# New order of look-ups, gathers and statistics for two experts, and another way of turning the rows of the other two

### What does this kernel compute?

```python
def reference(x, ctx_512, W0, ..., gate_up_proj, down_proj):
    x = x + _L0_xattn_ref(ctx_512, _layernorm(x, axis=-1), W0, ...)
    x = x + _L0_ffn_ref(_layernorm(x, axis=-1), gate_up_proj, down_proj)
    return x

def _L0_ffn_ref(x, gate_up_proj, down_proj):      # row n goes to expert n % 4
    x4 = x.reshape(B, G, E, H)
    gu = jnp.einsum('bgeh,ehd->bged', x4, gate_up_proj)
    gate, up = (gu[..., :I], gu[..., I:])
    inter = jax.nn.silu(gate) * up
    out = jnp.einsum('bgei,eih->bgeh', inter, down_proj)
    return out.reshape(B, N, H)
```

### What was edited?

Two parts. In the first, the lists of GpSimd, VectorE and TensorE for experts one and two get another order: some look-ups and gathers of GpSimd go behind others, the inverse of (1, 0) stands ahead of the gather (1, 2), VectorE does moments, `first_inner(2)` and the normalizations of expert two sooner, and `turned_low(0, 3)` and `r_low(7)` later. TensorE's list keeps its order, less the turns named below and some waits.

In the second, the tiles of experts three and four (e = 2, 3) are no longer turned by TensorE. VectorE transposes 32x32 blocks (`block_xn`), SyncE moves the blocks to their places with 16 transfers for each expert (`move_xn`), ScalarE and VectorE make HI and LO from that copy (`moved_xn`, `moved_low`). The columns then stand with the inner tiles first, and `silu_of` and `inner` put them back.

```diff
-        sb("raw_before", [P, BEFORE_WIDE])
+        sb("raw_before_acts", [P, B * E * D])
+        acts_raw = sb("acts_raw", [P, 2, KC, 2, D])
...
+        blocks = sb("blocks", [P, D // Q, B, Q])
...
+            def move_xn(e):
+                if e == 2:
+                    sp.wait_ge(y_done, E * B)
+                else:
+                    sp.wait_ge(up_done, 2 * KC)
+                sp.wait_ge(xn_blocked, B * (e - 1))
+                for i in range(P // Q):
+                    for q in range(P // Q):
+                        src = blocks[Q * i:Q * (i + 1), :, :, :].rearrange("r (k q) b t -> r k q (b t)", q=P // Q)
+                        sp.dma_start(acts_raw[Q * q:Q * (q + 1), (e - 1) % 2, :, LO, i * P:(i + 1) * P],
+                                     src[:, :, q, :]).then_inc(xn_moved[e - 2], 16)
...
             again_w()
+            move_xn(2)
             load_r(18)
...
             load_r(16)
+            move_xn(3)
             store_out(1, 0)
...
-            gather(1, 1)
-            gather(0, 1)
             follow(2, 0)
             x2_inverse(0, 1)
             follow(2, 1)
-            follow(0, 3)
             gather(2, 0)
-            gather(0, 2)
-            follow(1, 2)
+            gather(1, 1)
+            gather(0, 1)
             r_low(4)
             x2_inverse(0, 2)
             follow(3, 0)
             follow(3, 1)
             gather(3, 0)
-            follow(1, 3)
             gather(3, 1)
             gather(2, 1)
             x2_inverse(0, 3)
+            follow(0, 3)
+            follow(1, 2)
+            gather(0, 2)
+            follow(1, 3)
+            x2_inverse(1, 0)
             gather(1, 2)
             follow(2, 2)
-            x2_inverse(1, 0)
+            x2_inverse(1, 2)
             follow(2, 3)
             follow(3, 2)
-            x2_inverse(1, 2)
...
+            x2_inverse(3, 2)
             r_low(13)
             r_low(14)
             r_low(16)
             r_low(17)
-            x2_inverse(3, 2)
...
+            def moved_xn(e, k):
+                act.wait_ge(xn_moved[e - 2], 16 * 16)
+                nc.scalar.copy(xnT[:, (e - 1) % 2, k, HI, :], acts_raw[:, (e - 1) % 2, k, LO, :]).then_inc(xnT_hi, 1)
...
-                nc.scalar.activation(sil[:, c, :], bank[GATE_BANK[n]][:, :], ACT.Silu).then_inc(silu_made, 1)
+                gated, dst = bank[GATE_BANK[n]][:, :], sil[:, c, :]
+                if e >= 2:
+                    gated = gated.rearrange("p (i b t) -> p b i t", b=B, t=Q)
+                    dst = dst.rearrange("p (b i t) -> p b i t", b=B, t=Q)
+                nc.scalar.activation(dst, gated, ACT.Silu).then_inc(silu_made, 1)
...
             silu_of(1, 3)
+            moved_xn(2, 0)
+            moved_xn(2, 1)
+            moved_xn(2, 2)
+            moved_xn(2, 3)
             inner_high(1, 3)
...
+            def block_xn(e, b):
+                dve.wait_ge(xn_made, B * e + b + 1)
+                if e == 2:
+                    dve.wait_ge(up_done, B)
+                else:
+                    dve.wait_ge(xn_moved[0], 16 * 16)
+                nc.vector.transpose(blocks[:, :, b, :], xn[:, b, :].rearrange("p (j t) -> p j t", t=Q))\
+                    .then_inc(xn_blocked, 1)
+
+            def moved_low(e, k):
+                dve.wait_ge(xnT_hi, B * e + k + 1)
+                nc.vector.tensor_tensor(xnT[:, (e - 1) % 2, k, LO, :], acts_raw[:, (e - 1) % 2, k, LO, :],
+                                        xnT[:, (e - 1) % 2, k, HI, :].bitcast(F32), ALU.subtract).then_inc(xnT_lo, 1)
...
             first_inner(1)
-            r_low(7)
             x2_stats(0, 3)
             x2_moments(0, 3)
             x2_stats(1, 0)
             x2_stats(1, 1)
             normalize(0, 3)
+            x2_moments(1, 0)
+            x2_moments(1, 1)
             first_inner_low(1)
-            x2_moments(1, 0)
-            turned_low(0, 3)
             x2_stats(1, 2)
-            x2_moments(1, 1)
             x2_stats(1, 3)
             x2_moments(1, 2)
+            x2_moments(1, 3)
+            first_inner(2)
             normalize(1, 0)
+            turned_low(0, 3)
             normalize(1, 1)
             output(0, 0)
-            x2_moments(1, 3)
+            normalize(1, 2)
+            normalize(1, 3)
+            r_low(7)
             x2_stats(2, 0)
             x2_moments(2, 0)
-            first_inner(2)
-            normalize(1, 2)
-            normalize(1, 3)
             x2_stats(2, 1)
             turned_low(1, 0)
...
             normalize(2, 0)
+            block_xn(2, 0)
             x2_stats(2, 3)
             x2_moments(2, 2)
             inner(1, 0)
             normalize(2, 1)
+            block_xn(2, 1)
             first_inner_low(3)
             x2_moments(2, 3)
+            normalize(2, 2)
+            block_xn(2, 2)
+            normalize(2, 3)
+            block_xn(2, 3)
...
             inner_low(1, 2)
-            inner(1, 3)
-            normalize(3, 0)
+            moved_low(2, 0)
+            moved_low(2, 1)
+            moved_low(2, 2)
+            moved_low(2, 3)
+            normalize(3, 1)
             inner_low(1, 3)
-            turned_low(2, 3)
-            normalize(3, 1)
+            block_xn(3, 0)
+            block_xn(3, 1)
+            normalize(3, 2)
+            block_xn(3, 2)
+            normalize(3, 3)
+            block_xn(3, 3)
...
-            turn_xn(2, 0)
             pe.wait_ge(first_in_lo, 3)
             first_down(2)
```

More of the change, by code:

```diff
@@ L34 @@
 HEXP = 4
+Q = 32
 YB = 3
@@ L474, in build @@
         first.close()
+        again = ExitStack()
+        sb = sb_in(again)
+        sb("again_before", [P, BEFORE_CTX + 4 * KC * P + 2 * D])
+        blocks = sb("blocks", [P, D // Q, B, Q])
+        again.close()
         gsb = sb_in(stack)
@@ L513, in build @@
         Y_BANK = (7, 0, 2, 3, 5, 1, 2, 3, 7, 5, 0, 1, 2, 6, 5, 0)
-        XN_BANK = (4, 3, 3, 3, 2, 5, 3, 4, 4, 5, 1, 2, 6, 4, 3, 0)
+        XN_BANK = (4, 3, 3, 3, 2, 5, 3, 4)
         GATE_BANK = (4, 7, 5, 6, 2, 5, 2, 3, 3, 2, 7, 4, 6, 3, 3, 7)
@@ L563, in build @@
         xn_turned = sem("xn_turned")
+        xn_blocked = sem("xn_blocked")
+        xn_moved = [sem(f"xn_moved{e}") for e in range(2, E)]
         xnT_hi = sem("xnT_hi")
@@ L992, in turned_xn @@
                 else:
[L993 to L998, removed]
+                    act.wait_ge(y_done, E * (B - 1))
                     nc.scalar.copy(xnT[:, (e - 1) % 2, :, HI, b * P:(b + 1) * P], turned).then_inc(xnT_hi, 1)
+            def moved_xn(e, k):
+                act.wait_ge(xn_moved[e - 2], 16 * 16)
+                nc.scalar.copy(xnT[:, (e - 1) % 2, k, HI, :], acts_raw[:, (e - 1) % 2, k, LO, :]).then_inc(xnT_hi, 1)
             def first_silu(b):
@@ L1169, in _ @@
             r_high(10)
-            turned_xn(2, 0)
             inner_high(1, 0)
@@ L1176, in _ @@
             inner_high(1, 1)
-            turned_xn(2, 1)
-            turned_xn(2, 2)
             inner_high(1, 2)
-            turned_xn(2, 3)
             silu_of(1, 3)
+            moved_xn(2, 0)
+            moved_xn(2, 1)
+            moved_xn(2, 2)
+            moved_xn(2, 3)
             inner_high(1, 3)
@@ L1185, in _ @@
             r_high(15)
-            turned_xn(3, 0)
             r_high(16)
@@ L1190, in _ @@
             silu_of(2, 1)
-            turned_xn(3, 1)
             inner_high(2, 0)
-            turned_xn(3, 2)
-            turned_xn(3, 3)
+            moved_xn(3, 0)
+            moved_xn(3, 1)
+            moved_xn(3, 2)
+            moved_xn(3, 3)
             r_high(18)
@@ L1296, in normalize @@
                 dve.wait_ge(rstd_made, b + 1 if e == 0 else B + 2 * (e - 1) + b // 2 + 1)
-                if e > 0:
+                if e == 3:
+                    dve.wait_ge(xn_blocked, b + 1)
+                elif e > 0:
                     dve.wait_ge(xn_turned, B * (e - 1) + b + 1)
@@ L1326, in inner @@
                 dve.wait_ge(up_done, n + 1)
-                nc.vector.tensor_tensor(sil[:, c, :], bank[UP_BANK[n]][:, :], sil[:, c, :], ALU.mult)\
+                dst = sil[:, c, :]
+                wide_up = bank[UP_BANK[n]][:, :]
+                if e >= 2:
+                    dst = dst.rearrange("p (b i t) -> p b i t", b=B, t=Q)
+                    wide_up = wide_up.rearrange("p (i b t) -> p b i t", b=B, t=Q)
+                nc.vector.tensor_tensor(dst, wide_up, dst, ALU.mult)\
                     .then_inc(in_made, 1)
@@ L1553, in _ @@
             inner(1, 1)
-            normalize(2, 2)
             small_maxima()
@@ L1557, in _ @@
             x2_stats(3, 1)
-            normalize(2, 3)
-            turned_low(2, 0)
             x2_moments(3, 1)
@@ L1562, in _ @@
             r_low(11)
-            turned_low(2, 1)
             x2_stats(3, 2)
-            turned_low(2, 2)
             inner_low(1, 0)
+            inner_low(1, 1)
+            inner(1, 2)
             x2_stats(3, 3)
-            inner_low(1, 1)
             x2_moments(3, 2)
-            inner(1, 2)
+            inner(1, 3)
```

(54 more changed lines are left out.)

### What did one profiled run look like?

The page is one execution under the profiler, slowest core; times in us unless marked ns, Lnnn a source line. Parts: engine busy times, 40 slices in busy tenths (PEclk is TensorE's granted clock), DMA queues, the critical chain, the costliest instruction groups (busy, mean ns, idle before and its releaser), DMA issues.

```text
span 209.8 us, 2742 instructions
## 1 busy us (share of the span) xinstructions
PE 202.8 (97%) x890; PEld 159.2 (76%) x890; DVE 148.4 (71%) x298; ACT 99.8 (48%) x157; POOL 104.8 (50%) x82
## 2 busy tenths in 40 slices
PE   7999999999999999889999999999999999999992
PEld 3468677786888788678888888888888888888881
DVE  0599999989799664899867988863575652832733
ACT  3899999969856453123180323641553420132100
POOL 2000599676866678785769270648041035238300
PEclk9999999999999999999999999999999999999999
DMA  6999949365784904929999189752514754530106
GB/s 209 404 420 413 420 87 289 54 187 185 114 199 88 243 1 62 131 60 251 312 294 296 19 244 355 285 204 86 191 73 102 303 116 184 124 130 0 50 0 206
DMA packets 15201, 38.77 MB, mean 185 GB/s; under 512 B 2768, under 2 KB 2768, under 8 KB 14160
## 3 DMA queue, kind: packets, MB, share of 16 engines
q1 hardware_dynamic: 11936, 34.10, 47.3%
q0 software_dynamic: 2816, 4.20, 13.4%
q10 hardware_dynamic: 432, 0.27, 0.5%
HBM read 30.16 MB, written 8.40 MB: 184 GB/s over the span
## 4 chain that ended last, share of the span: by engine, by line
PE 85%; DMA 7%; DVE 3%; POOL 2%; issue 2%; ACT 0%; POOLq 0%; DVEq 0%
PE bank L1713 31%; PE bank L1649 21%; PE bank L1727 16%; PE bank L1641 7%; DMA f_table<-f_row 3%; PE bank L1700 3%; PE bank L1674 3%; PE bank L1663 3%; DMA x_sb<-y_table,ff_row 2%; PE bank L1753 2%; DMA ff_row<-f_table,f_row 2%; DVE x2stat L1286 1%; POOL x_sb L832 1%; DVE x_sb L1340 1%; PE bank L1689 1%
## 5 line engine op out<-in xcount | busy, mean ns | idle before, releaser
L1713 PE MATMUL bank<-acts,ring 128*128 128x512 f32 x288 | 67.8, 391 | 0.0
L1713 PEld LDWEIGHTS bank<-acts,ring 128*128 128x128 f32 x288 | 53.7, 188 | 11.0
L1649 PE MATMUL bank<-wide,acts 128*128 128x512 f32 x192 | 48.1, 405 | 0.0
L807 POOL TENSOR_TENSOR ring<-ring_raw,ring 128x1024 fp32r<-128x1024 f32 x13 | 32.5, 2509 | 28.4 <-ACT ring L938 19.4
L1649 PEld LDWEIGHTS bank<-wide,acts 128*128 128x128 f32 x192 | 35.7, 188 | 11.0 <-issue 3.2
L1727 PE MATMUL bank<-ring,wide 128*128 128x512 f32 x144 | 34.1, 391 | 0.0
L832 POOL DMA_INDIRECT x_sb<-y_table,ff_row x16 | 27.0, 1686 | 12.5 <-DMA y_table<-val 3.8
L1727 PEld LDWEIGHTS bank<-ring,wide 128*128 128x128 f32 x144 | 26.8, 188 | 5.5
L938 ACT CAST ring<-ring_raw 128x1024 fp32r<-128x1024 f32 x24 | 25.0, 1052 | 7.3 <-DMA ring_raw<-in_gate_up_t 5.3
L1674 PE MATMUL bank<-ring,first_xnT 128*128 128x512 f32 x96 | 23.4, 394 | 0.0
L813 POOL TENSOR_TENSOR acts<-hexp,acts 128x512 fp32r<-128x512 f32 x8 | 10.9, 1443 | 20.9 <-ACT acts L962 20.9
(11 more groups left out here) (85 smaller groups left out, 236.3 us busy)
## 6 DMA issues: line engine op xcount, KB each, us to landing
ring_raw<-in_gate_up_t SPq DMA_DIRECT2D x16, 512.0 KB, 6.2
x_sb<-in_x SPq DMA_DIRECT2D x4, 1024.0 KB, 12.8
ring_raw<-in_down_t SPq DMA_DIRECT2D x8, 512.0 KB, 6.8
y_table<-val SPq DMA_DIRECT2D x16, 256.0 KB, 4.8
out<-x_sb SPq DMA_DIRECT2D x16, 256.0 KB, 4.0
val<-in_x SPq DMA_DIRECT2D x4, 1024.0 KB
ctxT<-in_ctx_t SPq DMA_DIRECT2D x4, 256.0 KB, 6.0
wide_raw<-in_W_t SPq DMA_DIRECT2D x2, 512.0 KB, 6.3
```

The costliest lines, as they stand in the source:

```text
L807: nc.gpsimd.tensor_tensor(ring[:, r % RING, LO, :], ring_raw[:, r % RING, LO, :], ring[:, r % RING, HI, :].bitcast(F32), ALU.subtract).the ...
L1649: last = nc.tensor.matmul(bank[Y_BANK[n]][:, :], hT[:, b % 2, c, w, t * P:(t + 1) * P], W1p[:, c, v, :], start=False, stop=(c == KC - 1 an ...
L1713: last = nc.tensor.matmul(bank[(UP_BANK if half else GATE_BANK)[KC * e + c]][:, :], ring[:, r % RING, w, col:col + P], xnT[:, (e - 1) % 2, ...
```

### What were the times without the change?

| | before |
|---|---|
| median of 3 runs | 212.16 us (211.45 to 213.34) |
| the profiled execution | 211.72 us, span 209.8 us |
| PE busy | 202.8 us (97%) |
| DVE, ACT, POOL busy | 148.4, 99.8, 104.8 us |
| chain that ended last | PE 85%, DMA 7%, DVE 3%, POOL 2% |
| PE busy, 10 to 60 us, 60 to 110 us | 49.95 and 48.38 of 50 us |
| PE busy, each 10 us from 110 to 200 us | 10.00 |
| DVE busy, 110 to 120, 120 to 130, 130 to 140 us | 8.47, 8.28, 8.51 of 10 us |
| granted TensorE clock | 1.00, 0.99 in the last 10 us |

### What was predicted before the run?

TensorE was taken as the bound: +3.4 us from the new order and -3.5 us from removed transposes gave -0.1 us on 212.16 us, so 212.0 us, no change. Range 209.4 to 215.0 us.

### Faster or slower?

Slower: a run takes 1.9% more time than it did.

| | before | after |
|---|---|---|
| median (range) | 212.75 us (211.45 to 213.49, 4 runs) | 216.8 us (216.55 to 220.78, 4 runs) |
| ratio of the times | 1 | 1.0193, 95% interval 1.0121 to 1.0266 |
| profiled execution, span | 211.72 us, 209.8 us | 217.03 us, 215.2 us |
| PE busy | 202.8 us | 202.1 us |
| DVE busy | 148.4 us | 159.6 us |

What follows compares the result with a forecast made beforehand.

Steps and rivals of the forecast that it cites:

- TensorE's queue is the bound: Whole kernel: TensorE works 48.4 of 50 us up to 110 us, then without pause to 205 us, so it sets the end.
- The inverse of expert two's first pair comes later, the fourth gate waits 3.1 us for the split behind it: Expert one's fourth gate: inverse at 90.2 instead of 88.99 us, split at 92.2 us, so 3.1 us of new TensorE wait.
- The sum was closed at expert two's first gate: Expert two's first gate: moves from 97.79 to about 101.2 us, 3.4 us later, taken as the order's whole cost.
- The new order costs 3.4 us: Lists for experts one and two: new wait, later second inverse and added rounding pass, less small waits removed, cost 3.4 us.
- The clock was counted at full speed throughout: Whole kernel: the forecast has no term for a lower TensorE clock, only work and waits.
- Eight groups of transposes at 0.44 us give 3.5 us: Experts three and four: removing eight groups of four TensorE transposes, 0.44 us each, takes 3.5 us off the bound engine.
- the way to the slower side: Expert two's last down projections: blocks and copies stand ahead on VectorE, TensorE waits 3 us, kernel takes 215.0 us.
- The blocks are ready long before they are wanted: Expert three: blocks ready by about 115 us, in place by about 130 us, wanted at 138 us; counted as nothing.

### Why was the prediction wrong?

The prediction was no change: 212.0 us, with 3.4 us lost by the new order of the lists and 3.5 us won by the blocks that replace TensorE's transposes. The kernel took 216.8 us against 212.75 us.

**The main cause** is GpSimd's new list. With GpSimd's list alone put back, the changed kernel took 210.33 us, faster than the kernel before (212.48 us beside it, ratio 0.991). With VectorE's list put back and GpSimd's new it took 217.74 us (ratio 1.021). The new order of both lists without the blocks took 215.72 us, and the blocks without the new order 209.82 us, both beside 211.73 us.

GpSimd fetches rows in two steps, a look-up and a gather, and both need tables that land in DRAM. The new list puts two look-ups and a gather behind the last of these tables, 4.5 us of work (86.32 to 90.81 us), and one more look-up, already behind it, further back. In the stretch in which the engine waits for the tables it works less. Busy times of PE, PEld (TensorE's weight loads), DVE, ACT and POOL from 54 to 76 us, then the granted clock, the DMA engines' share and GB/s, before and after (POOL: 16.16 and 11.60 of 22 us; 12.25 us with the new order alone, in an execution that started as before):

```profile
54.00:76.00 22.00, 21.70 (x101) 17.69 (x101) 17.82 (x37) 11.75 (x17) 16.16 (x13) 1.00 0.64 140
54.00:76.00 22.00, 22.00 (x100) 17.85 (x100) 19.65 (x38) 13.97 (x21) 11.60 (x10) 1.00 0.66 144
```

So the look-up for batch two of expert three began at 94.66 us instead of 86.93 us, its gather at 102.02 us instead of 93.15 us, and VectorE had the rows at 107.70 us instead of 100.46 us. The last split of expert one, which stands behind them in VectorE's list, began at 117.02 us instead of 108.10 us. The list was put back as a whole; which of its calls matters most wasn't tested.

Point by point:

- *TensorE's queue is the bound.* Right. It is busy for 202.1 of 215.2 us, and the losses are waits and slow stretches of it.
- *The inverse of expert two's first pair comes later, the fourth gate waits 3.1 us for the split behind it.* The wait is there, 2.44 us in the changed kernel, but not for that reason. The inverse, counted 1.2 us later, wasn't late where an execution started as before (88.76 us with the new order alone, 88.99 us before): the sum started from the inverse ahead of it and left out that this one comes sooner, with a look-up less before it. The wait comes from VectorE's list, which puts the split behind the normalization. And it isn't what the change costs. With this split alone put back where it was, TensorE's wait there was gone and the kernel took 217.23 us, no faster. With GpSimd's list alone put back, a wait of 1.8 us stayed at this gate and the time was 210.33 us.
- *The sum was closed at expert two's first gate.* This is the step that failed. I read there that everything is 3.4 us late, and took what lies behind as shifted by the same. GpSimd's look-ups and gathers for expert three were shifted by more. With the early split put back, in an execution that started as before, the look-up for batch two of expert three began 4.8 us later than before (91.76 us), its gather 6.9 us later (100.02 us, with 3.47 us of wait for the look-up's rows, where it had none before), and the gathered rows' statistics 7.2 us later (107.62 us). VectorE stood still for 5.46 us ahead of them, as its list is fixed. TensorE then waited 3.99 us for the last split of expert one behind them, and 5.86 us with VectorE's old list beside GpSimd's new one.
- *The new order costs 3.4 us.* The new order alone cost 4.0 us, so the size was near, but in part by luck: expert two's first gate, where the sum put all of it, was 1.9 us later and not 3.4 us, and the rest arose behind it, with a wait of 1.8 us for expert three's first tile.
- *Why this look-up landed so late* stays open. It took 5.3 to 7.3 us to land in four kernels with GpSimd's new list (6.4 us in the changed kernel), where SyncE's reload of ctx (1 MB) was issued within a us of its start. With GpSimd's list put back the same look-up took 4.9 us, and the reload came 6 us behind its start. That fits, but no run moved the reload.
- *The clock was counted at full speed throughout.* It wasn't: twelve matmuls took 4.60 us behind the wait of 2.44 us (2.89 us at full speed in the kernel before), 4.42 us behind one of 3.99 us and 5.46 us behind one of 5.86 us. With the new order alone a wait of 2.57 us left the clock at full (2.99 us), so what decides at such waits stays open.
- *Eight groups of transposes at 0.44 us give 3.5 us.* Over-sized as a gain of the kernel, and this term failed too. The blocks alone gave 1.9 us by the medians (209.82 us for 211.73 us). TensorE's busy time fell by only 2.5 us (202.8 to 200.3 us), not 3.5 us, and its waits from 60 to 170 us rose from 1.5 to 1.9 us; why its work fell by less than the transposes' time on the chain isn't shown. Among the waits is a new one of 1.14 us at expert two's last down projection, since its split stands in VectorE's list behind four splits of the moved blocks (2.49 us) and a normalization that took 2.64 us in place of 0.55 us. I had named that place, at 3 us, as the way to the slower side. It was there with a third of the size, and isn't what made the kernel slower. The slow normalization ran beside a subtraction of GpSimd (131.63 to 134.02 us) and ended 0.3 us behind it. The kernel before has the same overlap (2.46 us), but there TensorE's split stands ahead of it. The Trainium skill, "SBUF — State Buffer", section "Who interferes with whom", says that VectorE's `tensor_scalar` can run in a mode that needs the port pair shared with GpSimd, and that the second to issue then fully blocks. The trace agrees: 2.64 us beside GpSimd's subtraction, which began just ahead of it, and 0.55 us in the median.
- *The blocks are ready long before they are wanted.* Too easy. SyncE took 10.5 us to issue the sixteen transfers (121.38 to 131.86 us in the changed kernel), 0.66 us each where a weight load took 0.3 to 0.5 us, and the three weight loads behind them were issued at 132.32 us instead of 120.72 us (at 125.03 us with the blocks alone). With the transfers put behind these loads, and the early split put back, the kernel took 224.42 us, against 217.23 us with the split put back alone.
- *What stays open:* the two parts cost 1.9% together, where the factors of each alone (1.0177 and 0.9899) make 0.7%. The intervals overlap, and the difference may be nothing. The traces point one way: with the new order alone the last split of expert one began at 112.45 us, when TensorE didn't yet want it, and with the blocks as well at 117.02 to 118.58 us, so what the blocks save TensorE it can lose again waiting there. In the changed kernel's trace TensorE also waited 1.8 us at expert three's third gate, on an output of VectorE behind a weight load that landed 14.3 us after its issue. That would be a price of the late blocks, but the run that was to test it tested something else.

### What carries over to other kernels?

An engine with a fixed list that is not the bottleneck still has places where it waits for data. Work done in them cost nothing here, and the same work moved behind the last arrival delayed what followed, so before calls are reordered count the idle time at their old place and at their new one. If a predicted wait lies on the way, follow the late engine's other consumers to the end of the stage as well: the wait of 2.44 us could be taken away here without any gain, since TensorE then waited 4.0 us further on, for a split behind rows that came 7.2 us late. Many small transfers in the list that also issues weight loads need their issue time in the sum, and their conditions matter as much as their place.

### What did the runs show of the hardware?

- A transfer of 64 KB between SBUF partitions (32 partitions, four pieces of 512 B from each) held SyncE for 0.66 us, more than a plain load of 512 KB (0.3 to 0.5 us). The Trainium skill, "DMA: Bandwidth & Descriptors", section "Issuing engines are not separate DMA queues", calls the sequencer's time to start a transfer usually small relative to the transfer. Here it was a quarter for one of them (0.66 us, with 2.6 us as the median from issue to landing), and sixteen in a row took 10.5 us to issue.
- VectorE's transpose of 32x32 blocks in a 128x512 fp32 tile took 0.71 us, about as much as its subtractions and products over such a tile (0.68 us).
- A wait of TensorE of 2.44 us was followed by a lower granted clock (0.79 from 92 to 100 us), and one of 2.57 us in the kernel with the new order alone was not.
- VectorE's normalization of a 128x512 fp32 tile, 0.55 us in the median, took 2.1 to 2.6 us where a subtraction of GpSimd on 128x1024 elements had begun ahead of it (2.46 us in the kernel before, 2.06 us in the changed one, 2.64 us with the blocks alone), and ended about 0.3 us behind it.
